# Query and key weights loaded in sixteen pieces between the token tiles

**Trace summary.** How to read it: one execution, slowest core, us unless ns; L and a number is a source line. 1 busy time by engine, 2 the same in 40 slices (tenths; PEclk the granted TensorE clock), 3 DMA queues, 4 the chain that set the end, 5 groups by cost and what they waited for, 6 DMA issues and landing times.

```text
span 4032.7 us, 60527 instructions; the slowest of 8 cores (4024.1 to 4032.7 us)
## 1 busy us (share of the span) xinstructions
PE 3938.9 (98%) x18634; PEld 1801.4 (45%) x18634; DVE 2177.2 (54%) x3468; ACT 1389.3 (34%) x2505; POOL 234.2 (6%) x339
## 2 busy tenths in 40 slices
PE   7899999999999999999999999999999999999998
PEld 3444444444444444444444444444444444444443
DVE  5376555655555655555555445464645455464645
ACT  5465243433323350505141232323232323323231
POOL 0000000000010001010101040000000000000000
PEclk9899999999999999999999999999999999999999
DMA  8645454454546657475656654455353645454551
GB/s 208 184 185 169 150 173 155 159 157 151 162 150 143 154 144 206 143 190 168 164 187 165 211 156 162 132 149 169 118 178 108 189 114 182 121 176 127 168 148 68
DMA packets 302578, 639.39 MB, mean 159 GB/s; under 512 B 143296, under 2 KB 161728, under 8 KB 298176
## 3 DMA queue, kind: packets, MB, share of 16 engines
q1 hardware_dynamic: 256112, 476.12, 40.9%
q0 software_dynamic: 46160, 159.40, 12.6%
HBM read 472.92 MB, written 162.53 MB: 158 GB/s over the span
## 4 chain that ended last, share of the span: by engine, by line
PE 94%; DVE 2%; DMA 2%; issue 1%; ACT 1%; DVEq 0%; ACTq 0%; SPq 0%; POOL 0%; POOLq 0%
PE xw L862 22%; PE pvk L656 5%; PE pvk L629 5%; PE xw L932 4%; PE yv L913 4%; PE xw L878 4%; PE yv L894 4%; PE xw L903 4%; PE xw L922 4%; PE yv L886 4%; PE xw L765 3%; PE yv L755 3%; PE xw L738 3%; PE xw L800 3%; PE xw L789 3%; PE yv L780 3%
## 5 line engine op out<-in xcount | busy, mean ns | idle before, releaser
L862 PE MATMUL xw<-v,p 128*128 128x512 bf16 x4096 | 891.2, 379 | 0.0
L862 PEld LDWEIGHTS xw<-v,p 128*128 128x128 bf16 x4096 | 400.9, 98 | 481.3
L1434 DVE TENSOR_TENSOR xw<-xw,s 128x512 f32<-128x512 f32 x352 | 246.1, 699 | 430.9 <-PE xw L932 315.2
L1108 ACT ACTIVATE yv<-xw 128x512 f32<-128x512 f32 x352 | 204.9, 582 | 528.8 <-PE xw L878 228.6
L1428 DVE TENSOR_TENSOR yv<-xw,s 128x512 f32<-128x512 f32 x352 | 244.4, 694 | 234.1 <-PE xw L789 198.8
L1649 DVE SCALAR_TENSOR_TENSOR hact<-xw,silu 128x512 bf16<-128x512 f32 x192 | 132.8, 692 | 323.7 <-ACT silu L1257 323.6
L1451 DVE TENSOR_TENSOR acc<-acc,p 128x1024 f32<-128x1024 f32 x248 | 301.6, 1216 | 10.7 <-ACT p L1119 6.1
L1100 ACT ACTIVATE s<-yv 128x512 f32<-128x512 f32 x352 | 210.1, 597 | 184.8 <-PE yv L990 81.4
L1251 ACT ACTIVATE silu<-yv 128x512 bf16<-128x512 f32 x192 | 114.7, 597 | 368.0 <-PE yv L886 368.0
L629 PE MATMUL pvk<-wv,xq 128*128 128x512 bf16 x1024 | 232.9, 385 | 3.0 <-DVE v L1328 3.0
L656 PE MATMUL pvk<-xq,mt 128*128 128x512 bf16 x960 | 210.7, 379 | 1.1 <-ACT mt L1192 1.1
(11 more groups left out here) (186 smaller groups left out, 5362.2 us busy)
## 6 DMA issues: line engine op xcount, KB each, us to landing
ring<-wc_d SPq DMA_DIRECT2D x192, 512.0 KB, 4.5
ring<-wc_d SPq DMA_DIRECT2D x192, 384.0 KB, 3.6
ring<-kc_d SPq DMA_DIRECT2D x128, 512.0 KB, 4.8
ring<-kc_d SPq DMA_DIRECT2D x128, 384.0 KB, 3.5
tt<-t SPq DMA_DIRECT2D x64, 512.0 KB, 5.1
z_d<-tt POOLq DMA_DIRECT2D x64, 512.0 KB, 3.6
tt<-z_d SPq DMA_DIRECT2D x64, 512.0 KB, 4.4
out<-tt POOLq DMA_DIRECT2D x64, 512.0 KB, 3.2
```

What stands on the lines that cost most here:

```text
L862: ins = e.matmul(out=xw[j % 2][:, hf * 512:(hf + 1) * 512], lhsT=p[:, ti * 1024 + j * 128:ti * 1024 + (j + 1) * 128], rhs=v[:, ti * 1024 + ...
L1434: e.tensor_tensor(out=pw[i], in0=px[i], in1=s5[i][:], op=ALU.add).then_inc(wb_set, 1)
```

**Timings so far.**

| what | value |
|---|---|
| time, median of 3 runs | 4031.2 us (4030.7 to 4219.11) |
| span of the profiled execution | 4032.7 us, core 5 (the cores: 4024.1 to 4032.7 us) |
| its own time | the 4032.7 us of its slowest core; no other is listed for it |
| PE busy | 3938.9 us, 98% |
| DVE, ACT, POOL busy | 54%, 34%, 6% |
| chain that ended last | PE 94%, DVE 2%, DMA 2% |

**Computes.**

```python
def _L0_attn_ref(t, W_qkv, b_qkv):
    qkv = jnp.einsum('bnd,ed->bne', t, W_qkv) + b_qkv
    Q = qkv[:, :, :D_K]
    K = qkv[:, :, D_K:2 * D_K]
    V = qkv[:, :, 2 * D_K:]
    scores = jnp.einsum('bqd,bkd->bqk', Q, K) / jnp.sqrt(jnp.float32(D_K)).astype(Q.dtype)
    attn = jax.nn.softmax(scores, axis=-1)
    return jnp.einsum('bqk,bkv->bqv', attn, V)
...
x = x + _layernorm(_L0_attn_ref(_layernorm(x, axis=-1), L0_attn_W_qkv, L0_attn_b_qkv), axis=-1)
x = x + _layernorm(_L0_ffn_ref(_layernorm(x, axis=-1), L0_ffn_w_gate, L0_ffn_w_up, L0_ffn_w_down), axis=-1)
```

**Change tried.** The two whole transfers become sixteen of an eighth of a matrix each, first eight of the query weights, then eight of the key weights. Three pieces are asked for in each group of four tiles, each when a given tile has been normalized (tiles 5, 6, 8, 9, 10, 12, and so on to 25). TensorE waits for all eight pieces of a matrix where it waited for one transfer.

```diff
     def pe_vecs(e):
         e.wait_ge(bqw_set, 8)
         e.wait_ge(bqk_cast, 1)
-        e.wait_ge(wq_ld, 16)
+        e.wait_ge(wq_ld, 16 * 8)
...
-        e.wait_ge(wk_ld, 16)
+        e.wait_ge(wk_ld, 16 * 8)
...
-        for pos in range(4):
-            pool_store_xt(e, pos)
-        e.dma_start(out=wqs[:].rearrange("d (c k) -> d c k", c=8), in_=wq_in).then_inc(wq_ld, 16)
-        pool_store_xt(e, 4)
-        e.wait_ge(x_normed, 22)
-        e.dma_start(out=wks[:].rearrange("d (c k) -> d c k", c=8), in_=wk_in).then_inc(wk_ld, 16)
-        for pos in range(5, NG):
+        c = 0
+        for pos in range(NG):
+            for j in range(4):
+                if c < 16 and pos > 0 and j != 2:
+                    e.wait_ge(x_normed, 4 * pos + j + 1)
+                    w, src, done = (wqs, wq_in, wq_ld) if c < 8 else (wks, wk_in, wk_ld)
+                    e.dma_start(out=w[:, (c % 8) * 1024:(c % 8 + 1) * 1024], in_=src[:, c % 8, :]).then_inc(done, 16)
+                    c += 1
             pool_store_xt(e, pos)
```

**Predicted.** TensorE was taken to set the opening stage's pace. Removing 12.2 + (1.01 - 0.61) + (4.64 - 3.62) = 13.6 us from 4031.2 gave 4017.6 us, predicted as 4018 us, between 4011 and 4028 us.

**After the run.** New time over old: 0.9974, so close to no change.

The changed kernel takes 4024.35 us in the median of 9 runs (the least is 4019.03), the kernel before 4031.2 us; the ratio is 0.9974, with a 95% interval of 0.9962 to 0.9985, so the change saves about 10.5 us (0.0026 x 4031.2), between 6 and 15 us by the interval. Some runs of every kernel here were disturbed (one die at a lower clock, up to 4856 us) and pull its plain median up; they are left out of the ratios, and of the medians given with the experiments. By that count the change stands at 4020.9 us, and the kernel before at 4031.3 us in the first session of experiments and 4033.1 us in the second.

A forecast was written before the change was run, and what follows sets the result against it.

The forecast's parts named there:

- one break in the stage: Opening stage: TensorE sets the pace at 3.9 us a tile, with one break, 12.2 us from 125.2 to 137.45 us.
- the 35.2 us: Token loads asked for during the first whole weight transfer take 35.2 us in the median, over the 27 us hidden.
- the free share of the early stretch: Transfer engines are at 0.70 from 50 to 75 us; pieces asked for from near 40 us would use the rest.
- The sum, 13.6 us taken off: TensorE near 125 us: 12.2 us stop plus slow transposes (1.01 against 0.61) and products (4.64 against 3.62) removed.
- nearly all of it reaches the end: Everything behind the opening stage waits for TensorE, so nearly all of the 13.6 us should come off the kernel's end.
- The last piece: Asked for after tile 25, near 117 us, it should land some 30 us before the products that read it.
- The feared price: Fuller early engines delay token loads and stores; three stops instead of one give about 4058 us; no separate chance given.

**Why the prediction was right, and which of its steps was off.**

The prediction was 4018 us, between 4011 and 4028 us; measured were 4024.35 us as the median of all nine runs and 4020.7 us by the ratio (0.9974 x 4031.2). The direction, the place of the gain and its mechanism in outline held.

**The main cause.** Asked for in two bunches of 4 MB read, the weights held up the loads of the token tiles: the last loads asked for between 84 and 103 us took about 35 us to land, more than the 27 us that seven buffers at 3.9 us a tile hide, and TensorE stopped once for 8.0 to 12.5 us on each core (10.8 us in the mean). With the sixteen pieces such a load lands in 10 to 11 us and no core stops there. A kernel that moves no query and key weights at all takes 4021.7 us, the changed one 4020.9 us: nothing of the bunches' cost is left that the times could show. (The prediction spoke of one break in the stage. TensorE also stands still for some 13 us up to 28 us, before and after the change, and that stop does not enter the sum.)

**Which transfer held the loads.** The prediction put the 35.2 us down to the first weight transfer being under way. The trace shows both at work. The load that stopped the core was asked for at 96.9 us, beside the first transfer (85.1 to 110.4 us), and landed at 132.6 us, just after the second (105.2 to 132.1 us); a load asked for at 93.0 us landed in 23.2 us. And with the same two whole transfers 43 us apart in place of 20, no token load took over 23.1 us on any core. So one whole transfer alone did not take the loads past 27 us; two of them close together did.

**That the transfers would use the free share of the early stretch: this step was off.** The prediction took the busy share of the transfer engines (0.70 early, 1.01 late) as the measure of harm. After the change they are full, 1.00 to 1.02, from 50 to 125 us, and nothing is late. And two whole transfers asked for as early as the first and the ninth piece, with the same bytes, take 4025.6 us, about half of the gain, with stops of 3.1 to 6.4 us on seven cores, behind a late store. What counts is how long a load or a store must wait for its turn, and that has two parts:

- The packets beside it. A whole transfer moves in 16 KB packets of about 1.75 us, a token load in packets of 0.159 us. With the weights in 2 KB packets of 0.173 us, but in the same two bunches at the same places, the token load lands in 10.7 us in place of 35.2, and the time is 4023.8 us. The Trainium skill, page "DMA: Bandwidth & Descriptors", section "Queues, rings and completion order", says that a transfer engine takes turns between the queues it has work for and changes only at the end of a packet. These landing times agree with it in direction: at one packet for one, an estimate from the packet times above, a token load gets about half of the time beside 2 KB packets and about a twelfth beside 16 KB ones.
- The line ahead of it. The store of each transposed group stands in GpSimd's own queue with the weights. In the kernel with small packets at the old places, with eight pieces ahead, such stores took 24.2 us in the median, and ScalarE, which must not overwrite the group, waited 6.3 us for one. Asked for by ScalarE instead they landed in 12.9 us and the last stops near 120 us were gone, at 4022.7 us. Beside two whole transfers the same move gained nothing (4026.4 us), with GpSimd's store of the value weights in the same stretch too; whether the large packets or that store kept the stops is not shown. The Trainium skill, the same page, section "Issuing engines are not separate DMA queues", says that asking from several engines only saves the time of the request. The runs with small packets differ from that: the stage became 2.2 us shorter (12.1 against 9.9 us gained) because one transfer no longer stood behind another.

The change cures both, since never more than two or three pieces are under way. Small packets alone left stops of 3.1 us in the mean; spreading alone is enough: sixteen pieces at the same places but in 16 KB packets take 4020.9 us too.

**The sum, 13.6 us taken off.** It came from the profiled core: a stop of 12.2 us, and 1.4 us of work at half clock after it. For that core it was close: 14.6 us in the stage, of which 1.0 us was there at 28 us already, before any piece was asked for, and 13.4 us at the end. As a forecast for the time it was somewhat too large (10.5 us by the ratio, though its interval of 6 to 15 us holds 13.6), and this is the term that was mis-sized: the profiled core's stop was among the longest, 12.2 us against 10.8 us in the mean of the cores. Which core ends last changes from run to run, so the mean is the better measure: it fell by 11.4 us in the profiles.

**That nearly all of it reaches the end.** In the mean of the cores it does, 12.9 us at 200 us and 11.4 us at the end, but not core by core: one core ends with 17.9 us and core 7 with 2.8 us. Of the 11.4 us that core 7 had gained at 200 us it loses some 3 us between 400 and 600 us, 2.4 us between 800 and 1000 us and 2.6 us near 2250 us. At the first two places TensorE waits longer at the turn of two attention blocks than in the core's profile before (2.6 against 1.1 us, and 2.0 against 1.1 us), and its clock drops behind the wait. Near 2250 us the waits are the same in both profiles (4.4 us), but the clock stays at half for 6.8 us in place of 3.4. The timeline of core 7, and the windows (span, PE busy, clock, DMA share, GB/s):

```profile
527.28 1.12 PE L789 MATMUL xw<-tq,ring 128*128 128x512 bf16 x4 [2.61 <-ACT yv L1108]
528.19 1.91 PE L746 MATMUL yv<-xq,ring 128*128 128x512 bf16 x4
529.90 1.82 PE L780 MATMUL yv<-tq,ring 128*128 128x512 bf16 x4
```

```profile
525.00:530.00 5.00, 2.72 (x9) 0.81 0.14 52
530.00:535.00 5.00, 5.00 (x21) 0.85 0.61 213
```

Four matmuls take 1.8 to 1.9 us in place of 1.03, the granted clock being 1.2 and not 2.4 GHz for 3.4 us. Such drops come on other cores in other kernels (on one core of the kernel without weight transfers at 527 and 950 us, for one), so they scatter the cores by a few us and no run ties them to the change. Why the wait was 2.6 us here and 1.1 us before was not tried.

**The margins.** The last piece was to land some 30 us before its first reader. It is asked for at 115.9 us, pieces asked for from 103 to 120 us land in 11.4 us, and the first product with the key weights comes at 145.1 us: some 18 us, because the stage itself became shorter. The feared price, several stops from fuller early engines, did not come on any core.

**What to carry to other kernels.**

A large load that is not urgent should be cut and spread so that only a piece or two of it is under way when something urgent is asked for; look at the time from request to landing of the urgent transfers, and compare it with what their buffers hide, rather than at the share of busy transfer engines. Look also at what shares its queue: a store that frees a buffer waits for everything ahead of it. And when a stop is read from the slowest core, read it on all cores, since the slowest is slow partly through it and the next one sets the time.

**What the runs showed of the hardware that was not expected.**

Moving the same bytes in 2 KB packets and not in 16 KB packets cost the transfer engines little: the packets of both matrices took 27.8 to 29.5 us of all sixteen engines in the kernel before, 29.5 to 30.7 us in small packets at the same places, and 29.5 to 33.7 us in the changed kernel, where they stand beside the token loads all the time. And engines that are full by the profile for 75 us did not delay a transfer that had its turn often by more than its buffers hide: token loads landed in 10 to 13 us there, against 3.9 to 5.6 us in the median with no weights beside them.
